# Vision-transformer layer on 8 cores: three reorderings inside the queues of GpSimd, ScalarE and VectorE

### Which function is being tuned?

```python
h = patches(x) @ W_proj.T + b_proj              # 64 patch tokens per image, width 192
h = concat([cls_tok, h], axis=1)                # one class token ahead of them
h = h + attention(layernorm(h))                 # causal, 12 heads of 64, scores / 8
h = h + moe_ffn(layernorm(h))                   # 8 experts of 128, 2 chosen, and a shared one

# attention
q, k, v = x @ W_Q + b_Q, x @ W_K + b_K, x @ W_V + b_V
pattern = softmax(where(causal, q @ k.T / 8, -1e5))
out = (pattern @ v) @ W_O + b_O
# layernorm: (x - mean) / sqrt(var + 1e-5)
```

### Which lines change?

On GpSimd, the wait for the first half of `wqk` and the copy of the key bias go behind the two `inverse_deviation` calls of the first norm. On ScalarE, the copy of the second half of tile 0's values goes ahead of the exponential of unit 3. On VectorE, the shift of unit 3's scores goes ahead of the probabilities of unit 2. No operation is added, removed or altered.

```diff
@@ gpsimd
             nc.gpsimd.tensor_copy(mask_b[:], mask[:]).then_inc(consts, 1)
+            inverse_deviation(mv1[:, 0, 1:2], ln1[0], 3)
+            inverse_deviation(mv1[:, 1, 1:2], ln1[1], 3)
             pool.wait_ge(d_qk[0], 16)
             nc.gpsimd.tensor_copy(k[:, :, :, NQ], bk.unsqueeze(2).to_broadcast([P, HP, IMG])).then_inc(kcls_set, 1)
-            inverse_deviation(mv1[:, 0, 1:2], ln1[0], 3)
-            inverse_deviation(mv1[:, 1, 1:2], ln1[1], 3)
             nc.gpsimd.memset(cw[:].bitcast(F32), 0.0)
@@ scalar
             exp(2)
             keep_v(0, 0)
+            keep_v(0, 1)
             exp(3)
-            keep_v(0, 1)
             keep_p(0)
             keep_p(1)
@@ vector
             probabilities(1)
             shift(2)
+            shift(3)
             probabilities(2)
-            shift(3)
             probabilities(3)
```

### Where does the old version spend its time?

How to read it: one execution, slowest core, us unless ns; L and a number is a source line. 1 busy time by engine, 2 the same in 40 slices (tenths; PEclk the granted TensorE clock), 3 DMA queues, 4 the chain that set the end, 5 groups by cost and what they waited for, 6 DMA issues and landing times.

```text
span 69.4 us, 1499 instructions; the slowest of 8 cores (67.3 to 69.4 us)
## 1 busy us (share of the span) xinstructions
PE 61.9 (89%) x589; PEld 48.2 (69%) x589; DVE 32.4 (47%) x102; ACT 23.5 (34%) x63; POOL 22.7 (33%) x53
## 2 busy tenths in 40 slices
PE   5995599479999999999599989899999999999950
PEld 2363389139987988565458868799887786879940
DVE  0151021095216756966735564641897701993040
ACT  0890001030669285834665020112920603300000
POOL 5454000424000599960000320320000089998100
PEclk9999999999999999999999999999999999999999
DMA  0697899999999510000000000000000000000101
GB/s 0 191 207 220 263 292 302 366 308 284 327 351 334 234 41 0 0 5 5 0 0 9 0 0 0 0 0 9 0 0 0 0 0 0 0 5 0 57 2 57
DMA packets 2187, 6.71 MB, mean 97 GB/s; under 512 B 250, under 2 KB 772, under 8 KB 2180
## 3 DMA queue, kind: packets, MB, share of 16 engines
q1 hardware_dynamic: 2168, 6.61, 31.0%
q10 hardware_dynamic: 12, 0.00, 0.1%
HBM read 6.42 MB, written 0.20 MB: 95 GB/s over the span
## 4 chain that ended last, share of the span: by engine, by line
PE 62%; DMA 14%; DVE 10%; ACT 4%; SPq 3%; issue 2%; POOL 1%; DVEq 0%
DMA wqk<-w_qk 14%; PE pair L489 12%; PE pair L522 9%; PE pair L499 7%; PE pair L450 6%; PE pair L346 4%; PE pair L329 4%; PE pair L312 3%; PE pair L337 3%; PE pair L438 3%; DVE s L782 2%; ACT s L656 2%; DVE smax L780 2%; SPq L184 2%; DVE rsum L789 2%
## 5 line engine op out<-in xcount | busy, mean ns | idle before, releaser
L489 PE MATMUL pair<-x_a,wffn 128*128 128x257 f32 (+2 forms) x48 | 8.9, 336 | 0.3 <-ACT x_a L717 0.3
L489 PEld LDWEIGHTS pair<-x_a,wffn 128*128 128x128 f32 x48 | 7.2, 191 | 1.4 <-ACT x_a L717 0.4
L300 PE MATMUL pair<-pix 128*128 128x192 f32 x24 | 5.6, 360 | 1.5 <-DMA pix<-first 1.5
L294 PE MATMUL pair<-const-bfloat16-1.0 128*128 128x512 bf16 x15 | 6.0, 529 | 0.8 <-PEq L998 0.8
L522 PE MATMUL pair<-w,hid 128*128 128x192 f32 x36 | 6.6, 332 | 0.0
L300 PEld LDWEIGHTS pair<-pix 128*128 128x128 f32 x24 | 4.4, 210 | 2.8 <-DMA pix<-first 2.7
L522 PEld LDWEIGHTS pair<-w,hid 128*128 128x128 f32 x36 | 5.8, 190 | 0.5 <-DVE hid L871 0.3
L860 DVE TENSOR_TENSOR hid<-pair,silu 128x257 f32<-128x257 f32 (+2 forms) x8 | 3.6, 454 | 4.1 <-ACT silu L676 4.0
L676 ACT ACTIVATE silu<-pair 128x257 f32<-128x257 f32 (+2 forms) x8 | 3.2, 409 | 6.5 <-PE pair L499 6.4
L642 ACT ACTIVATE q<-pair,wqk 128x128 f32<-128x128 f32 x12 | 3.5, 365 | 4.9 <-PE pair L348 4.9
L499 PE MATMUL pair<-x_d,wffn 64*128 64x257 f32 (+2 forms) x48 | 5.0, 342 | 0.0
(11 more groups left out here) (152 smaller groups left out, 117.3 us busy)
## 6 DMA issues: line engine op xcount, KB each, us to landing
wffn<-w_ffn SPq DMA_DIRECT2D x3, 576.0 KB, 14.4
wqk<-w_qk SPq DMA_DIRECT2D x2, 588.0 KB, 10.5
pix<-first SPq DMA_DIRECT2D x3, 320.0 KB, 5.5
w<-w SPq DMA_DIRECT2D x1, 864.0 KB, 16.7
wv<-w_v SPq DMA_DIRECT2D x1, 576.0 KB, 13.3
wo<-w_o SPq DMA_DIRECT2D x1, 576.0 KB, 12.8
pix<-second SPq DMA_DIRECT2D x2, 192.0 KB, 7.8
out<-y_out SPq DMA_DIRECT2D x2, 96.0 KB
```

The costliest lines, as they stand in the source:

```text
L294: pe.matmul(dst[:, 0:columns], warm, nc.const_aps.tensor(1.0, [P, columns], BF16), start=True, stop=True)
L300: mm = pe.matmul(bank(t)[:, 0:D], x, pix0[:, c, 0:D], start=(c == 0), stop=(c == KC - 1))
L489: pe.matmul(bank(b + m)[:, i * width:(i + 1) * width], wffn[:, g, w:w + P], x2_a[:, x0:x0 + width], start=(i == 0), stop=False, skip_group ...
```

### How long did it take before?

| | us |
|---|---|
| time, median of 3 | 71.89 (71.64 to 73.05) |
| the profiled execution, its time | 71.42 |
| its span, slowest core (core 1) | 69.4 |
| spans of the eight cores | 67.3 to 69.4 |
| TensorE busy | 61.9 (89%) |
| VectorE, ScalarE, GpSimd busy | 32.4, 23.5, 22.7 |
| TensorE idle ahead of the first turn of normalised tokens (L312), core 1 | 1.27 |
| the same idle time on the seven other cores | 0.68 to 0.99 |

### What happened to the run time?

The edit saved 3.3% of the run time.

| | before | after |
|---|---|---|
| time, median, us | 72.02 (71.64 to 73.05) | 69.44 (69.09 to 69.98) |
| the profiled execution, its time | 71.42 | 69.09 |
| its span, slowest core | 69.4 (core 1) | 66.7 (core 5) |
| spans of the eight cores | 67.3 to 69.4 | 65.1 to 66.7 |

The ratio of after to before is 0.9665, with a 95% interval of 0.9576 to 0.9753: faster, by 3.4%. The ratio leaves out one slow execution of the kernel before (73.05 us), which its median includes: without it the means are 71.89 and 69.49 us, a difference of 2.4 us. The prediction was 69.9 us, in a range of 69.3 to 70.8; the measured time lies near the lower end of the range.

A forecast was written before the change was run, and what follows sets the result against it. TensorE, busy 89% of the span, was taken as the bound, so only its idle places count: 1.27 + 0.84 = 2.1 us on core 1, about 1.7 on others, about 1.95 on the slowest, giving 69.9 us, range 69.3 to 70.8.

The forecast's parts named there:

- The step on the first norm: GpSimd, first norm: with the power ahead of the bias copy, TensorE's idle time before the first turn goes, 1.27 us.
- The step on the landing of the weights: Queries after the first norm: they start near 14.1 us, still behind the weights' landing near 13.0.
- The step on the softmax: Last softmax: unit 3's shift starts near 30.1 us, its exponential near 31.9; at most 0.84 us of TensorE idle returns.
- the share of the value copy: ScalarE, last softmax: with the value copy also gone from behind the exponential, the product could start about 1 us earlier.
- The step on unit 2's probabilities: VectorE, last softmax: they come 1.3 us later, about 32.6; their turn is not due before about 35, costing nothing.
- The step on the remainder: After the first norm: TensorE is the chain up to unit 1's scores, and everything moves earlier with it.
- The sum: Whole kernel: 1.27 + 0.84 = 2.1 us on core 1, about 1.7 on the others, about 1.95 on the slowest.

### Why was the prediction right, and which of its terms were off?

**The main cause.** Each of two engine queues held ready work behind a wait that the work did not need, and both stood on TensorE's path. The first, and the larger in the traces, is on GpSimd. To copy a bias, it waited for the first half of the query weights, which landed on the slowest core near 13.0 us, while the variance of tile 0 lay ready since 10.68. The power that the norm needs, the normalised tile and TensorE's turn of it all stood behind that wait. The Trainium skill, TensorE: Matmul & The Clock Gate, in the section "Architectural detail: the array is 16× 32×32, not 1× 128×128", says that ScalarE and VectorE take their queues strictly first in, first out, and so does each of GpSimd's processors. The traces agree, since the power ran only behind the copy (13.05, then 13.21), with its own input 2.5 us old. With the GpSimd reordering alone, the stretch from the start of tile 1's embedding to the second turn, that of tile 1, fell from 6.4 to 7.0 us to 5.23 on every core, and the ratio of times was 0.9876 (0.9800 to 0.9953). With all three reorderings, but the wait for the weights put back ahead of the powers and only the copy left behind them, that stretch was 5.8 to 6.6 us; counted from the landing, 0.16 us less than in the kernel before. So it is the wait and not the copy.

The second cause is on ScalarE. The exponential of unit 3 (the last of the four softmax units, in tile 1) waited for its shift, the subtraction of the row maximum, which stood on VectorE behind unit 2's probabilities; and behind the exponential stood copies that the attention product of tile 0 needs. With the ScalarE and VectorE reorderings alone the ratio was 0.9839 (0.9768 to 0.9910), and the stretch from the second turn to the attention product fell from 16.14 to 15.23 us. By the slowest spans the norm gave more (1.45 us against 1.05), by the times the softmax did (1.1 us against 0.9); the intervals of the two ratios overlap.

**The step on the first norm: right in mechanism, too small.** It took TensorE's idle time ahead of the first turn, 1.27 us on the slowest core, as the whole gain. Measured it was 1.78 (7.01 to 5.23 us from the start of tile 1's embedding to the second turn), and on each of the other cores too it was 0.5 us more than the idle time. TensorE was also held up behind that point. The start of the turn moved by 1.43 relative to the embedding. The 1.27 of idle time counts from the modelled end of the filler matmuls, whose result nobody uses and which only keep TensorE busy, and the turn can start 0.16 ahead of that end. The turn's second half no longer waited for the second half of the normalised tile, 0.20 (0.42 to 0.22 us until the next instruction). And the queries started 0.14 sooner behind the filler matmuls (0.72 to 0.58), because ScalarE's copy of the turned tile no longer stood behind statistics that themselves stood behind the normalising. When tile 1's statistics alone were put ahead of the normalising, that last wait shrank by 0.29 us and the turn's did not, which tells the two apart. Filler matmuls between a turn and the queries make such delays hard to see: TensorE is busy, and yet late.

**The step on the landing of the weights: right, its time half a microsecond late.** The queries were to start near 14.1 us on the slowest core, still behind the landing. In the kernel after they start at 13.64, on a core whose embedding of tile 1 began at the same 10.78 us; the difference is what the step on the norm lacked. They find the weights there, as the bias copy does at 13.96. After the change every core takes 5.23 or 5.24 us from the start of tile 1's embedding to the second turn, whenever its weights land. The landing of the weights no longer sets a core's end; that of the pixels does. In the kernel before, the slowest core was last in both.

**The step on the softmax: the size right, the share of the value copy wrong.** 0.84 us was forecast as the most that TensorE could give back; 0.91 came, because here too the idle time counts from the modelled end of the matmuls ahead, and the product started 0.07 us before it (31.24 against 31.31 on the slowest core after). But the forecast wanted the copy of the second half of tile 0's values gone from behind the exponential as well. It added both gains to about 1 us and cut the sum at the idle time, so this part was not tested by the total. With the shift moved alone, the stretch was already 15.23 us; with the value copy moved alone it was 15.76. The 0.38 us of the value copy are real only while the shift is late: then ScalarE idles 1.00 us ahead of the exponential, and work moved into that gap is free. With the shift moved, that idle time is gone; exponential and value copy both stand between the first value copy and the probability copies, and their order is all the same, as the product then starts where TensorE's own value matmuls end. The moves do not add up, 0.91 + 0.38, because both use the same idle time.

**The step on unit 2's probabilities: right.** They were to come 1.3 us later at no cost. Counted from the second turn they came 1.27 us later; they ended at 30.89 us on the slowest core after, and their turn came at 32.94, 2 us later.

**The step on the remainder: right.** From the attention product to the end it was 35.4 to 35.5 us in every kernel run, whatever moved ahead of it, so what was won stayed won.

**The sum.** For core 1 it was 2.1 us, and the two profiled executions give 2.69. For the time of the slowest core 1.95 us was forecast, and 2.4 were measured, a ratio of 0.9665 (0.9576 to 0.9753) where 0.972 was forecast. That is near the 2.3 us that the average core gained. The time landed in the range, 0.14 us from its lower end, because the range had room for the half microsecond by which the norm was under-counted, and not because the sum was close.

**What stays open.** With the GpSimd reordering alone the slowest span fell by 1.45 us but the time by only 0.7 to 0.9. The time stood on average 0.5 us further above the span than in the kernel before, and no profile shows what lies in that part.

### What carries over to other kernels?

In a queue worked in order, look at each wait for a transfer and ask whether what stands behind it was ready before the data landed; the trace shows it as a long wait on DMA on an engine that is nearly idle, followed by a short operation that the busiest engine waits for. The Trainium skill, Perfetto Trace Analysis, Optimization Strategy, advises to find the gaps of the engine that matters and what would make their dependencies start sooner; here the gap on TensorE (1.27 us) named the place, but the gain (1.78 us) was had only by measuring the stretch up to the next fixed point, since small delays behind the gap went with it. When two moves fill the same idle time of one engine, test each alone before both are counted.

### What did the runs show of the hardware?

The first weights land at different times on the eight cores of one execution: the bias copy that waited for them started at 10.93 us on the earliest core of the kernel before and at 13.05 on the latest, with pixels that allowed the embedding of tile 1 at 9.24 to 10.78. From the start of the copy to the second turn each core took 4.74 us, so what the wait cost a core was set by how far its weights landed behind its pixels: 1.78 us on core 1, 1.2 on the least affected and 1.39 on the average core. That the slowest core lost most is so in this execution and no rule. With all three reorderings but the wait put back ahead of the powers, the slowest core had a first stretch of 6.18 us, and two cores that ended 1.1 and 1.7 us sooner had 6.61.

One core lost more than the delay of its pixels. In the run with only the shift moved, TensorE of core 1 idled 1.54 us for its pixels, up to 7.16 us, and was then granted half the clock. The columns of the first row are the busy times of the engines, and PEclk is the granted clock:

```profile
core 1: us, PE busy (x) PEld busy (x) DVE busy (x) ACT busy (x) POOL busy (x), PEclk, DMA share, GB/s
5.00:7.00 2.00, 0.61 (x4) 0.17 (x2) 0.00 (x0) 0.34 (x1) 0.35 (x1) 1.00 0.82 195
7.00:9.00 2.00, 1.84 (x5) 1.10 (x5) 0.00 (x0) 0.00 (x0) 0.00 (x0) 0.59 1.05 245
9.00:11.00 2.00, 1.25 (x5) 1.20 (x5) 0.00 (x0) 0.00 (x0) 0.00 (x0) 0.50 0.91 258
11.00:13.00 2.00, 2.00 (x8) 1.54 (x7) 0.77 (x4) 0.32 (x1) 0.00 (x0) 0.50 1.06 299
13.00:15.00 2.00, 2.00 (x11) 2.00 (x10) 0.60 (x2) 0.00 (x0) 0.71 (x2) 0.70 0.95 328
15.00:17.00 2.00, 2.00 (x12) 1.28 (x11) 1.12 (x5) 0.57 (x3) 0.34 (x1) 1.00 1.00 311
```

TensorE was busy for 0.61 us of the two from 5 to 7 us; the clock then fell from full speed (2.4 GHz) to 0.50 of it (1.2 GHz) and came back between 13 and 15 us, behind steady work. The ten embedding matmuls started at 13.76 us on that core, where the seven others had them at 9.3 to 10.6, and its span was 69.9 us against 66.8 to 68.0. The last group of tile 0's pixels came 1.97 us later than on core 0 (9.80 against 7.83), and from there to the ten embedding matmuls core 1 took 3.96 us, where core 0, at full clock, took 2.14. So about 1.8 us of the loss go with the lower clock. On that core the weights had landed before the pixels were worked off, so that the wait for them, the main cause here, cost next to nothing: with the GpSimd order of before, the first stretch was 5.45 us, against 5.23 without the wait, and it began at a clock not yet back at full.
